# Quantile graph layer on eight cores: order of evacuation, un-permute tiles and sums in the tail, and 16-bit key lists

## The edit

In the tail, ScalarE evacuates group 6 ahead of the parts of batch 0; the un-permute tiles are made one at a time, with those in place 3 and 4 of its list moved (place 3 stays ahead of the sums of batch 1, place 4 goes behind the parts of batch 2). TensorE sums class 2 right after the gather of group 6, then takes the parts of batch 0 in turns with classes 1 and 5, issues `hidden_layer(2)` ahead of `last_layer(1)`, and has fewer `keep_busy` matmuls. SyncE issues the rows of groups 4 and 5 and the places later. The lists are written as 16-bit keys straight away, and four small flag operations go from VectorE to GpSimd.

```diff
@@ -289,7 +289,6 @@
         kept = sb("kept", [P, T, SHORT], FP32)
-        lists = sb("lists", [P, T, LIST], FP32)
         present = sb("present", [P, T, LIST], FP32)
@@ -483,6 +482,7 @@
+        flags_made = sem("flags_made")
         flag_part = sem("flag_part")
@@ -572,16 +572,16 @@
                 if g == 4:
-                    sp.wait_ge(own_moved, 1)
+                    sp.wait_ge(rows_out, LATE + 1)
                 elif g == 5:
-                    sp.wait_ge(rows_out, LATE + 1)
+                    sp.wait_ge(gathered_sum, 2)
                 at = 0
...
                     at += n
-            sp.wait_ge(gathered_sum, 2)
+            sp.wait_ge(gathered_sum, 3)
             sp.dma_start(place_row[:, :],
@@ -712,6 +712,14 @@
             pool.tensor_tensor(x_sb[:, :, :], x_sb[:, :, :], x_own[:, :, :], ALU.add).then_inc(b2_ready, 1)
+
+            pool.wait_ge(srec_in, 2)
+            pool.tensor_tensor(flags[:, 0, :], srec[:, :, R_DEG], caps[:, :], ALU.subtract).then_inc(flags_made, 1)
+            pool.wait_ge(late_keys_ready, 2)
+            pool.tensor_tensor(flags[:, 2, 1:2], place[:, 1:2], beyond[:, :], ALU.mult).then_inc(flags_made, 1)
+            pool.tensor_tensor(all_flags[:, 3 * T:3 * T + LIST], top_list[:, 4, :], over_slots[:, :],
+                               ALU.mult).then_inc(flags_made, 1)
+            pool.tensor_scalar(flags[:, 1, :], kill[:, :, 2], 1.0 - 2.0 * N, None, ALU.add).then_inc(flags_made, 1)
@@ -941,11 +949,9 @@
                 once = note(nc.vector.tensor_tensor(L1, L0, gone[:, 0, :], ALU.subtract))
-                note(nc.vector.tensor_tensor(flags[:, 0, :], srec[:, :, R_DEG], caps[:, :], ALU.subtract))
                 dve.wait_ge(*once)
...
                 note(nc.vector.tensor_copy(kill[:, :, 0], own))
-                note(nc.vector.tensor_tensor(flags[:, 2, 1:2], skip, beyond[:, :], ALU.mult))
                 dve.wait_ge(*twice)
@@ -970,7 +976,6 @@
                 dve.wait_ge(*closed)
-                note(nc.vector.tensor_tensor(all_flags[:, 3 * T:3 * T + LIST], L4, over_slots[:, :], ALU.mult))
                 dve.wait_ge(*killed)
@@ -981,21 +986,18 @@
                 dve.wait_ge(*top)
-                last = note(nc.vector.scalar_tensor_tensor(lists[:, 0, :], L5, kill[:, 0, 2:3], L5, ALU.not_equal, ALU.mult))
+                note(nc.vector.scalar_tensor_tensor(kept_keys[:, 0, :], L5, kill[:, 0, 2:3], L5, ALU.not_equal, ALU.mult),
+                     late_keys_ready)
                 dve.wait_ge(*others)
-                listed.append(note(nc.vector.tensor_tensor(lists[:, 1:T, 0:SHORT], kept[:, 1:T, :], srec[:, 1:T, 0:SHORT],
-                                                           ALU.mult)))
-                dve.wait_ge(*listed[0])
-                note(nc.vector.tensor_copy(kept_keys[:, :, :], lists[:, :, :]), late_keys_ready)
-
-                note(nc.vector.tensor_scalar(flags[:, 1, :], kill[:, :, 2], 1.0 - 2.0 * N, None, ALU.add))
+                listed.append(note(nc.vector.tensor_tensor(kept_keys[:, 1:T, 0:SHORT], kept[:, 1:T, :],
+                                                           srec[:, 1:T, 0:SHORT], ALU.mult), late_keys_ready))
...
                 dve.wait_ge(*listed[0])
-                listed.append(note(nc.vector.tensor_scalar(present[:, :, :], lists[:, :, :], 0.0, None, ALU.is_gt)))
+                listed.append(note(nc.vector.tensor_scalar(present[:, :, :], kept_keys[:, :, :], 0.0, None, ALU.is_gt)))
@@ -1099,6 +1101,7 @@
                 f = flag_row
+                dve.wait_ge(flags_made, 4)
                 step(nc.vector.tensor_reduce(f[:, 2:3], all_flags[:, :],
@@ -1220,7 +1223,7 @@
             note(nc.vector.memset(below[:, :], -SMALLEST), below_made)
-            note(nc.vector.memset(lists[:, :, :], 0.0))
+            note(nc.vector.memset(kept_keys[:, :, :], 0.0))
             note(nc.vector.memset(beyond[:, :], 1.0))
@@ -1457,22 +1460,22 @@
             take_gathered(3)
+            unplace_tiles(0, 1)
             take_gathered(4)
-            unplace_tiles(0, 1)
+            unplace_tiles(1, 1)
             take_gathered(5)
...
             sums_of(0)
-            unplace_tiles(1, 1)
+            unplace_tiles(2, 1)
             hidden_of(0)
             weight_matrices(2)
+            take_gathered(6)
             take_part(0, 0)
-            unplace_tiles(2, 1)
+            weight_matrices(1)
             take_part(0, 1)
-            weight_matrices(1)
+            weight_matrices(5)
             take_part(0, 2)
-            take_gathered(6)
-            weight_matrices(5)
-            unplace_tiles(3)
+            unplace_tiles(3, 1)
             sums_of(1)
@@ -1484,6 +1487,7 @@
             take_part(2, 2)
+            unplace_tiles(4, 1)
             unplace_tiles(5, 1)
@@ -1786,7 +1790,7 @@
                 if i == 0:
-                    pe.wait_ge(late_keys_ready, 1)
+                    pe.wait_ge(late_keys_ready, 2)
                 broadcast_row(LATE + i)
@@ -1800,24 +1804,23 @@
             pe.wait_ge(rows_out, len(ROW_BANKS))
-            gather(6, {1: lambda: hidden_layer(0), 4: lambda: last_layer(0), 7: lambda: subtract_part(0, 0)})
+            gather(6, {1: lambda: hidden_layer(0), 4: lambda: last_layer(0)})
+            sum_class(2)
+            subtract_part(0, 0)
+            sum_class(1)
             subtract_part(0, 1)
-            sum_class(2)
-            sum_class(1)
             unplace_batch(0)
+            sum_class(5)
             hidden_layer(1)
-            sum_class(5)
+            hidden_layer(2)
             last_layer(1)
-            hidden_layer(2)
             keep_busy(3, 3)
             subtract_part(1, 0)
-            keep_busy(2, 3)
             last_layer(2)
...
             subtract_part(1, 1)
-            keep_busy(3, 3)
             subtract_part(2, 0)
-            keep_busy(3, 3)
+            keep_busy(2, 3)
             subtract_part(2, 1)
```

## The program it belongs to

```python
def _L0_gnn_ref(x, adj, mask, W1, b1, W2, b2):
    adj_d = _dilate_adj(adj, mask)          # nodes with over 10 neighbours lose every skip-th, both ways
    agg = _weighted_nanquantile_agg(x, adj_d > 0)   # sort neighbours per channel, 3 interpolated ranks
    out = x + agg
    h = relu(einsum('bnc,ch->bnh', out, W1) + b1)
    y = einsum('bnh,ho->bno', h, W2) + b2
    return y * mask[..., None]
h = maximum(layernorm(x), 0.0)
return x + _L0_gnn_ref(h, adj, nodemask, W1, b1, W2, b2)
# x (8, 1024, 64) f32, adj (8, 1024, 1024) f32, W1 (64, 128), W2 (128, 64)
```

## The kernel as it stood

| what | us |
|---|---|
| time before, median of 3 (lowest, highest) | 100.14 (99.81, 100.63) |
| profiled execution: its own time | 100.15 |
| profiled execution: span of the slowest core (4) | 98.3 |
| spans of cores 0, 1, 2, 3 | 97.0, 97.2, 96.6, 95.8 |
| spans of cores 5, 6, 7 | 95.7, 96.2, 96.6 |
| mean granted TensorE clock of core 4; of 3; of 5 | 0.964; 0.968; 0.982 |
| busy of core 4: PE, DVE, ACT, POOL | 80.6, 76.4, 65.6, 22.7 |
| its share of the chain that ended last: PE, DMA, ACT, DVE | 51%, 13%, 12%, 11% |

### Profiler output for the unedited kernel

How to read it: one execution, slowest core, us unless ns; L and a number is a source line. 1 busy time by engine, 2 the same in 40 slices (tenths; PEclk the granted TensorE clock), 3 DMA queues, 4 the chain that set the end, 5 groups by cost and what they waited for, 6 DMA issues and landing times.

```text
span 98.3 us, 3826 instructions; the slowest of 8 cores (95.7 to 98.3 us)
## 1 busy us (share of the span) xinstructions
PE 80.6 (82%) x1568; PEld 66.1 (67%) x1568; DVE 76.4 (78%) x298; ACT 65.6 (67%) x156; POOL 22.7 (23%) x77
## 2 busy tenths in 40 slices
PE   0193799787999998995999999999199999999900
PEld 0071254253656998994999999789089996888900
DVE  3695067899979999999999999999937999930320
ACT  6007787906955999686775284999999995684000
POOL 7999596000004500000071077000000000000000
PEclk9999999999999999999999999999855799999999
DMA  1999999100000032103430000000000000000030
GB/s 38 212 248 297 313 327 348 37 2 11 0 7 0 14 73 15 44 18 83 121 126 7 9 8 0 7 0 7 0 0 0 0 7 0 0 3 7 0 110 17
DMA packets 3275, 6.18 MB, mean 63 GB/s; under 512 B 1142, under 2 KB 1846, under 8 KB 3254
## 3 DMA queue, kind: packets, MB, share of 16 engines
q1 hardware_dynamic: 3254, 5.90, 21.3%
HBM read 5.34 MB, written 0.54 MB: 60 GB/s over the span
## 4 chain that ended last, share of the span: by engine, by line
PE 51%; DMA 13%; ACT 12%; DVE 11%; SPq 4%; issue 3%; DVEq 0%
PE ps L1619 18%; DMA adj_in_sb<-in_adj 13%; PE ps L1650 7%; PE ps L1728 5%; SPq L566 4%; DVE gather_hot L881 3%; ACT diag L1405 3%; PE ps L1569 3%; PE ps L1532 3%; ACT signs L1435 2%; ACT off_place L1431 2%; PE ps L1645 2%; PE ps L1679 2%; PE ps L1664 2%; PE ps L1517 2%
## 5 line engine op out<-in xcount | busy, mean ns | idle before, releaser
L1041 DVE TENSOR_TENSOR arena<-arena 128x256 f32<-128x256 f32 (+5 forms) x45 | 14.2, 338 | 2.9 <-ACT arena L1397 2.0
L1619 PE MATMUL ps<-h_parts,gather_hot 128*128 128x64 bf16 x480 | 15.1, 193 | 1.2 <-issue 1.2
L1619 PEld LDWEIGHTS ps<-h_parts,gather_hot 128*128 128x128 f16 x480 | 14.4, 98 | 1.6 <-issue 1.5
L1288 ACT ACTIVATE signs<-adj_in_sb,below 128x1024 f16<-128x1024 f32 x8 | 9.2, 1148 | 7.5 <-DMA adj_in_sb<-in_adj 7.3
L1049 DVE TENSOR_TENSOR arena<-arena 128x256 f32<-128x256 f32 (+5 forms) x42 | 13.6, 341 | 0.0
L1517 PE MATMUL ps<-eyes,ones_h 128*128 128x256 f16 x53 | 9.7, 340 | 4.7 <-POOL key_rows L641 4.7
L1619 PE MATMUL ps<-h_parts,adj_in_sb 128*128 128x64 bf16 x384 | 12.4, 193 | 0.1
L1619 PEld LDWEIGHTS ps<-h_parts,adj_in_sb 128*128 128x128 f16 x384 | 11.8, 98 | 0.8 <-issue 0.8
L1517 PEld LDWEIGHTS ps<-eyes,ones_h 128*128 128x128 f16 x53 | 6.0, 122 | 7.3 <-POOL key_rows L641 4.7
L1392 ACT ACTIVATE arena<-ps,kept 128x64 f32<-128x64 f32 x25 | 5.7, 319 | 6.0 <-PE ps L1619 5.2
L1405 ACT ACTIVATE diag<-ident,wgt 128x128 f32<-128x128 f32 x27 | 8.3, 390 | 0.0
(11 more groups left out here) (219 smaller groups left out, 153.7 us busy)
## 6 DMA issues: line engine op xcount, KB each, us to landing
adj_in_sb<-in_adj SPq DMA_DIRECT2D x8, 512.0 KB, 10.1
x_sb<-in_x SPq DMA_DIRECT2D x1, 256.0 KB, 2.8
place_row<-turned_rows SPq DMA_DIRECT2D x1, 256.0 KB, 3.9
table<-h_sb SPq DMA_DIRECT2D x1, 256.0 KB, 2.4
out<-yb SPq DMA_DIRECT2D x2, 128.0 KB, 2.7
placed_rows<-turned_rows SPq DMA_DIRECT2D x1, 192.0 KB, 4.4
placed_rows<-turned_rows SPq DMA_DIRECT2D x1, 160.0 KB, 4.2
placed_rows<-turned_rows SPq DMA_DIRECT2D x1, 128.0 KB, 5.4
```

What stands on the lines that cost most here:

```text
L1041: firsts.append(larger and note(nc.vector.tensor_tensor(exchange_at(k, m, c, larger), exchange_at(k, m, c, first), exchange_at(k, m, c, se ...
L1288: act.activation(signs[:, t, :], adj_in_sb[:, t, :], ACT.Sign, bias=below[:, 0:1], accum_out=acc[:, t:t + 1]).then_inc(signed, 1)
L1619: last = nc.tensor.matmul(gathered_ps[bank_of[g]][:, j, :], hot[:, t, j * P:(j + 1) * P], h_parts[:, t, part, :], start=(t, j, part) == (0 ...
```

## Expected

The prediction took TensorE to bound the gathers and ScalarE's program order the tail. Only the tail was to gain, 1.5 to 2.4 us, taken as 1.9 us, giving 98.2 us, range 97.0 to 99.9.

## On the chip

The edit cost 3.7% of the run time.

| what | before | after |
|---|---|---|
| median, us (lowest, highest) | 100.38 (99.81, 101.19) | 103.81 (103.65, 104.72) |
| ratio, 95% interval | | 1.037 (1.028 to 1.047) |
| profiled execution, its own time | 100.15 | 103.65 |
| its longest span | 98.3 (core 4) | 101.9 (core 2) |
| longest pause of TensorE in the gathers, by core | none to 1.21 | 2.32 to 4.51 |

The kernel became 3.7% slower. The forecast was 98.2 us. In the profiled execution after the change one die of four cores took over 1% longer than the other at a lower granted clock; the other executions of that kernel, where the dies agree, took as long (103.72 to 104.72 us).

What follows compares the result with a forecast made beforehand.

Steps and rivals of the forecast that it cites:

- later rows: Through the gathers: rows issued later change almost nothing; a few tenths of a microsecond on VectorE are hidden behind TensorE.
- VectorE's end moves 2.0 us earlier: Tail: evacuating group 6 at once removes VectorE's 2.03 us idle before the sort of class 0.
- the lowered clock: Tail, core 4: TensorE's wait and slow sums go, some 2 to 4 us there, less where the clock held.
- the gain of 1.5 to 2.4 us: Tail: ScalarE sets the end, with class 0 sums at 87.2 to 88.1 against 89.65; 1.9 us taken.
- The two tiles ahead of the last sums: Tail, ScalarE: after batch 2's last part at 82.6 to 83.5, two 2.3 us tiles bring class 0 sums to 87.2 to 88.1.
- The other side: Tail: TensorE's new 1.5 to 2 us wait lowers the clock, the extra tile delays class 0 sums 1 us: 101.2 us.
- Lists and flags: Through the gathers: 16-bit lists and flags on GpSimd change almost nothing, since TensorE is the limit.

## Review

### Why the prediction was wrong

**The main cause.** The wait of SyncE (the engine that issues these transfers) ahead of the rows of group 4 was made later, so that the rows were issued at 43.3 us instead of 36.6 on core 2. With the rows of group 4 early again and the rest of the change kept, the kernel took 99.89 us (ratio to the kernel before 0.998, 0.995 to 1.001) instead of 103.81. The kernel before with that one wait made late took 104.7 us (1.053, 1.039 to 1.066). The chain is this: the 160 KB of group 4 are now in flight while TensorE runs through a dense stretch of matmuls, and the next 16 KB packet of instructions starts late. On core 2 it started 9.0 us after the one before it; the packets come 3.4 to 4.3 us apart on a core that did not pause. TensorE stops for 2.3 to 4.5 us in the middle of the gathers, on every core, and goes on 1.3 to 1.5 us after the end of that packet. Behind the longer pauses its granted clock falls, and on core 2 36 matmuls take 1.94 us instead of 1.21. The rows of group 5, issued 2.0 us behind the first of group 4, land after 5.9 to 8.1 us instead of 2.9 to 4.4. In every run with group 4 late they followed within 2.0 us, so whether they have a part in the delay was not separated.

**The step that failed.** The prediction said that later rows "should change almost nothing", since TensorE is the limit through the gathers. It reckoned only with VectorE, which needs the rows, and with a few tenths of a microsecond there, hidden behind TensorE. VectorE waited 1.0 to 1.8 us for the rows of group 4, and the pause of TensorE did not follow from that: it is ahead of a matmul of group 3. The prediction did not ask what else the transfers share the DMA engines with. A row of the kernel before held the hint: an idle time of TensorE marked "issue", 1.21 us on core 4, ahead of the last matmul of group 1. There too the instruction packet came late, at 43.76 us, just as the last packets of group 4's rows went (the last at 44.03). These rows were slow already then, 5.4 us for the first 128 KB, but fell into a stretch where TensorE lost little by it.

**What TensorE waited for.** It waited for a block of its own instructions. Two things show it. First, ten filler matmuls more at the very start of TensorE's list moved the pause nine matmuls forward, from the 126th to the 117th, on all eight cores; a wait for data, a semaphore or a bank would have stayed at its matmul. Second, in the gathers of the eight profiles (the two kernels and the six runs) TensorE has 73 pauses over 0.2 us marked "issue", and each ends 1.16 to 1.57 us after the end of a 16 KB instruction packet on queue q8. The landing of the rows does not hold through: with group 4 alone late TensorE went on up to 1.8 us after it or 0.9 us before it. The profile does not name the engine that a packet is for, but only TensorE has a list that long: core 2 records 1562 matmuls and as many weight loads, and 293 instructions of VectorE. The older pause and the new place lie 127 matmuls apart, each with a weight load, that is 254 instructions. The Trainium skill, "Runtime: NRT & Kernel Launch", section "Instruction fetch mechanics", says that instructions are refilled in blocks of 16 KiB, 256 instructions, by a DMA queue of the sequencer, and that crossing a boundary is mostly hidden. The size of the packets and the spacing agree. By the Trainium skill's 256 instructions a block, an estimate, the 14 packets of q8 hold 3584, and TensorE's 3124 recorded ones fit in them. The hiding does not hold here, with up to 4.51 us open after the change and 5.18 us with group 4 alone late, and the measurement decides.

**What the tail gave.** The prediction said that VectorE's end moves 2.0 us earlier. Counted from the end of the last gather, the weighing of class 0 ends after 18.0 us on core 4 before and after 16.0 us after the change: right. It also said that the lowered clock goes: the ten weighted sums took 2.34 us and take 1.25 us, also right for core 4. But it read the gain of 1.5 to 2.4 us off that core. Six of the eight cores had kept their clock at that place, with ten sums in 1.25 us. On core 1 before, the last gather ends at 69.0 and the final addition begins at 91.9, 22.9 us; after, where the clock held, it is 22.5 us (core 4). That term measured 0.4 us, not 1.9.

**The two tiles ahead of the last sums.** The prediction let ScalarE set the end, since one more un-permute tile stands ahead of the sums of class 0. It had these sums at 87.2 to 88.1 for a gather that ends at 68.75. That is 18.5 to 19.4 us behind the gather; measured were 18.9 us on all eight cores. So the mechanism was sized well, and the price it left out is behind it: TensorE waits 1.51 us for these sums, and on seven of eight cores the granted clock then falls (with ten fillers more at the start of TensorE's list it did on six). On core 2 the next 36 matmuls take 2.13 us where core 4, with its clock at full, takes 1.21, and the tail takes 24.1 us instead of 22.5. The fall is frequent and not certain. With only the rows of group 4 early again, four cores had the wait of 1.51 us, on three of them the clock held and the tail took 22.5 us, and on the fourth it fell and the tail took 24.0. Four others had lost clock earlier, behind the wait for the sums of batch 2 (1.05 us), and with it their sums of class 0 came later; their tails took 22.9 to 23.6 us. In the two runs that kept the old tail and had late rows all sixteen tails took 22.8 to 23.4 us. So the new tail gains 0.3 to 0.9 us where the clock holds, costs that much or more where it falls, and the slowest of eight cores is one of the latter. That fits the kernel time: with all rows issued as before and the tail as changed it was 100.08 us beside 100.02. No run held the clock up to prove it.

**The order is not badly chosen for all that.** With the rows as before and the fifth un-permute tile made early again, the kernel took 101.26 us, 1.2% more than with the tile late: TensorE then waits 1.16 and 1.76 us for the sums of the middle batches. Behind these waits the granted clock was 0.57 to 0.79 from 80 to 88 us on all eight cores. Either place of the tile opens a wait of TensorE; a third was not tried.

**The other side.** The way to a slower kernel that the prediction named was a wait of the hidden layer of batch 2, 1.5 to 2 us, that lowers the clock later in the tail: 101.2 us. After the change that wait was 1.05 us, and the granted clock stayed at full speed from 80 to 88 us on all eight cores; it fell behind the wait for the sums of class 0 instead. With group 4 early again it did fall behind the earlier wait on four cores, and that kernel still took 99.89 us. This way explains none of the 3.7%.

**Lists and flags.** The prediction expected no change from the 16-bit lists and the flags on GpSimd. The kernel that kept them and put the rows back is at 0.998 of the kernel before, together with the new tail; neither was timed alone.

### What to carry to other kernels

Before a transfer is moved, list what else is in flight in its new place, and count TensorE's own instructions among it: in a long unrolled stream of matmuls, an idle time marked "issue" that keeps its distance in instructions is the sign. The DMA list of a narrow window then shows when the instruction packet came. The test is cheap: put a few fillers at the start and see whether the pause moves by about as many. And read a tail's gain from the cores whose clock held, not from the slowest core of one execution.

### What the runs showed of the hardware

- The rows of group 4 (128 and 32 KB, from DRAM to all partitions) needed 5.5 and 7.5 us on core 2 after the change, and 5.1 and 6.6 us before it, so they were slow in both; the 192 KB of group 5 needed 7.8 us instead of 4.1 behind them. From 45 to 49 us all DMA engines of that core together moved 27 GB/s at a busy share of 0.11, and from 49 to 53 us 137 GB/s. They are not short of bandwidth in the first stretch; what they wait for no run here shows.
- The wait of TensorE ends 1.16 to 1.57 us after the end of a 16 KB instruction packet, 73 times of 73. With group 4 early again, core 1 passed the boundary (the last matmul of group 1) at 44.26 us and the packet started at 44.74. After the change core 2 passed it at 45.15, and the packet started at 50.77. It started within 0.14 us of the last 256-byte packet of group 4's rows on four cores, and 1.1 to 1.9 us ahead of it on the other four.
- Between 45.15 and 50.77 us 372 data packets started on core 2's 16 DMA engines, which were busy 17% of the time. The Trainium skill, "DMA: Bandwidth & Descriptors", section "Queues, rings and completion order", says that each DMA engine takes turns between the queues packet by packet. By that rule alone the instruction packet would pass after a few data packets; here it started 5.6 us behind the boundary, so something else held it. That stays open, and whether rows sent in smaller transfers would let it pass was not tried.
- After pauses of 3.2 to 4.5 us the next 36 matmuls took 1.94 to 2.13 us; after pauses of 2.3 to 2.6 us they took 1.21 (cores 1, 5 and 7). On core 2 the granted clock was 0.57 from 53.0 to 56.5 us. After the tail's wait of 1.51 us it fell on seven of eight cores, and on core 4, with the same wait, it did not; with group 4 early again it held on three of the four cores with that wait.
